# Attention scores computed twice, with keys down for the exponential, and a guard pass on GpSimd

**Trace summary.** The page is one execution under the profiler, slowest core; times in us unless marked ns, Lnnn a source line. Parts: engine busy times, 40 slices in busy tenths (PEclk is TensorE's granted clock), DMA queues, the critical chain, the costliest instruction groups (busy, mean ns, idle before and its releaser), DMA issues.

```text
span 2087.1 us, 37565 instructions
## 1 busy us (share of the span) xinstructions
PE 1891.4 (91%) x12842; PEld 1671.0 (80%) x12842; DVE 1246.6 (60%) x2494; ACT 688.8 (33%) x1317; POOL 335.7 (16%) x541
## 2 busy tenths in 40 slices
PE   3878888887399989999999899899999999999998
PEld 3766666666288978998999799799989988999998
DVE  3998899898277575445444544544454454444444
ACT  2666666765322212222222222222222222222222
POOL 4343544443300031002000200200020011000000
PEclk9999999999599999999999999999999999999999
DMA  4656556563100111001000100000010000000000
GB/s 91 85 89 92 75 89 92 78 89 51 51 3 0 41 41 41 0 0 41 1 0 1 42 0 0 29 12 0 0 42 0 0 1 1 0 0 11 21 20 31
DMA packets 80590, 65.90 MB, mean 32 GB/s; under 512 B 38664, under 2 KB 75632, under 8 KB 78448
## 3 DMA queue, kind: packets, MB, share of 16 engines
q1 hardware_dynamic: 80496, 64.66, 16.9%
HBM read 30.98 MB, written 8.39 MB: 19 GB/s over the span
## 4 chain that ended last, share of the span: by engine, by line
PE 67%; DVE 3%; issue 1%; ACT 0%; DVEq 0%; ACTq 0%
PE psum L994 34%; PE psum L981 33%; DVE h_hi L883 1%; DVE h_lo L885 1%; ACT h_raw L817 0%; DVE stage L937 0%; PE psum L1021 0%; PE psum L1041 0%; DVE x L893 0%; DVE w_lo L857 0%; ACT w_hi L809 0%; DVE x L959 0%; PE psum L1031 0%; DVE bit L931 0%; DVE tried L933 0%
## 5 line engine op out<-in xcount | busy, mean ns | idle before, releaser
L817 ACT ACTIVATE h_raw<-psum,b 128x512 f32<-128x512 f32 x512 | 351.8, 687 | 1145.1 <-PE psum L981 1145.1
L883 DVE CAST h_hi<-h_raw 128x512 fp32r<-128x512 f32 x512 | 245.7, 480 | 694.7 <-ACT h_raw L817 690.8
L994 PE MATMUL psum<-w_hi,h_hi 128*128 128x256 f32 x2048 | 581.9, 284 | 38.6 <-DVE h_lo L885 36.4
L994 PE MATMUL psum<-w_hi,h_lo 128*128 128x256 f32 x2048 | 579.3, 283 | 0.0
L994 PE MATMUL psum<-w_lo,h_hi 128*128 128x256 f32 x2048 | 579.0, 283 | 0.0
L994 PEld LDWEIGHTS psum<-w_hi,h_hi 128*128 128x128 f32 x2048 | 389.0, 190 | 68.2 <-DVE h_lo L885 42.5
L981 PE MATMUL psum<-x2T_hi,w_hi 128*128 (+1 forms) x1024 | 411.8, 402 | 9.1 <-DVE w_lo L857 4.9
L994 PEld LDWEIGHTS psum<-w_lo,h_hi 128*128 128x128 f32 x2048 | 395.4, 193 | 18.7
L981 PE MATMUL psum<-x2T_lo,w_hi 128*128 (+1 forms) x1024 | 407.1, 398 | 0.0
L885 DVE TENSOR_TENSOR h_lo<-h_raw,h_hi 128x512 fp32r<-128x512 f32 x512 | 393.0, 768 | 17.7
L981 PE MATMUL psum<-x2T_hi,w_lo 128*128 (+1 forms) x1024 | 400.8, 391 | 0.0
(11 more groups left out here) (142 smaller groups left out, 1461.7 us busy)
## 6 DMA issues: line engine op xcount, KB each, us to landing
q_stk<-q_hi SPq DMA_DIRECT2D x64, 128.0 KB, 4.2
k_stk<-k_hi SPq DMA_DIRECT2D x64, 128.0 KB, 4.9
stage<-in_w1T SPq DMA_DIRECT2D x8, 1024.0 KB, 4.8
stage<-in_w2T SPq DMA_DIRECT2D x8, 1024.0 KB, 6.8
x<-in_x SPq DMA_DIRECT2D x16, 256.0 KB, 2.7
ctx_raw<-in_ctxT SPq DMA_DIRECT2D x16, 256.0 KB, 3.5
k_stk<-k_lo SPq DMA_DIRECT2D x32, 128.0 KB, 5.0
q_stk<-q_lo SPq DMA_DIRECT2D x32, 128.0 KB, 5.5
```

The source lines that it names most:

```text
L817: act.activation(h_raw[j % 2][:], h_bank[j % HB], ACT.Gelu_apprx_tanh, bias=b1_now[s][:, j:j + 1]).then_inc(gelu_done, 1)
L883: dve.tensor_copy(h_hi[j % HN][:], h_raw[j % 2][:]).then_inc(h_hi_done, 1)
L994: last = pe.matmul(y_bank[y][:, c, :], a[j % HN][:, tok], m[s][:, j, :], start=(j == 0 and i == 0 and c % 2 == 0), stop=(j == JC - 1 and i ...
```

**Starting point.**

| what | us |
|---|---|
| median of 3 runs (2084.38 to 2129.05) | 2087.05 |
| the profiled execution's own time, and its span | 2087.1 |
| TensorE busy | 1891.4 (91%) |
| VectorE busy | 1246.6 (60%) |
| ScalarE busy | 688.8 (33%) |
| GpSimd busy | 335.7 (16%) |
| first and last start of an exponential (L350) | 42.1, 524.9 |
| last logits copied, end of attention (L524) | 565.2 |
| experts stage, to the end | about 1,520 |

**Task.**

```python
q, k, v = norm(x) @ Wq.T + bq, ctx @ Wk.T + bk, ctx @ Wv.T + bv      # per head
qk = where(isnan(qk), -inf, q @ k.T)
attn = softmax(qk); attn = where(isnan(attn), 0, attn); v = where(isnan(v), 0, v)
x = x + norm(attn @ v + norm(x)) * gamma + beta
# then 8 experts of width 1024 on all tokens, each gated by its logit
# if that logit is at or above the 6144th smallest one:
x = x + sum_e gate_e * (gelu(norm(x) @ w1[e].T + b1[e]) @ w2[e].T + b2[e])
```

**Modification.** The scores are computed twice. Once with queries down the partitions, for the maxima alone, one batch ahead. The negated maxima are split in a high and a low part on GpSimd, transposed on TensorE, kept by ScalarE and stacked by a DMA as two more rows of the contraction beside two rows of ones. The second computation has keys down the partitions and gives scores minus maxima; ScalarE takes the exponential of a whole head, 128x512, straight into the tile from which TensorE multiplies by v. There is no transpose of probabilities and no copy of them on VectorE. A pass of GpSimd in place over each head's tile takes NaN away, with two operations (min with 3e38, max with 0); the two passes over v have two operations now as well. The product with v is turned by a VectorE transpose, and goes to token order without a trip through memory. The q and k stacks of both halves of the heads share one buffer, with a second one for the next batch, and the pipeline starts one batch earlier.

```diff
+    HALF, PARTS, MAX_ROW = P // 2, 3 * DH, 3 * DH
...
-    PROBS = 2
-    probs = [sb(f"probs{i}", [P, TB, S]) for i in range(PROBS)]
...
+    max_parts = [sb(f"max_parts{h}", [P, TB, 2, UH]) for h in range(2)]
+    max_rows = [sb(f"max_rows{h}", [2 * UH, S], F32R) for h in range(2)]
...
-        def store_z(b, h):
-            wait(sp, z_ready, 2 * b + h + 1)
-            alone(sp, sp_passed)
-            sp.dma_start(io["z_rows"][col(2 * b + h)].rearrange("o h p x -> p (o h) x"),
-                         z[h][:].rearrange("p h c d -> p h (c d)")).then_inc(z_stored[h], 16)
-
-        def load_z(b, h):
-            wait(sp, u_ready, b)
-            alone(sp, sp_passed)
-            wait(sp, z_stored[h], 16 * (b + 1))
-            alone(sp, sp_passed)
-            sp.dma_start(t[:, h, :], io["z_rows"][col(2 * b + h)].rearrange("o h (r s) x -> (o h r) (s x)", s=DH // TB)).then_inc(t_loaded, 16)
...
+        def stack_max(n, par, h):
+
+            wait(sp, max_rows_ready, 2 * n + h + 1)
+            at = HALF * h + MAX_ROW
+            sp.dma_start(q_stk[par][at:at + 2, :, :].bitcast(F32), max_rows[h][:].bitcast(F32)).then_inc(max_stacked[h], 16)
...
+        def guard(b, h, k):
+            wait(pool, exp_done, head(b, h, k) + 1)
+            alone(pool, pool_passed)
+            pool.tensor_scalar(probsT[k], probsT[k], HUGE, 0.0, ALU.min, ALU.max).then_inc(probsT_ready, 1)
+
+        def split_max(b, h):
+            unit = 2 * b + h
+            wait(pool, max_done, head(b, h, UH))
+            wait(pool, max_full, unit - 1)
+            alone(pool, pool_passed)
+            of = neg_max[:, UH * h:UH * (h + 1), :].rearrange("p j c -> p c j")
+            pool.tensor_copy(max_parts[h][:, :, 0, :].bitcast(F32R), of).then_inc(max_hi_done, 1)
+            wait(pool, max_hi_done, unit + 1)
+            pool.tensor_tensor(max_parts[h][:, :, 1, :], of, max_parts[h][:, :, 0, :], ALU.subtract).then_inc(max_split, 1)
...
+                        pool.tensor_scalar(v_pos[:], v_raw[:], HUGE, 0.0, ALU.min, ALU.max).then_inc(v_pos_done, 1)
...
+                        pool.tensor_scalar(v_raw[:], v_raw[:], 0.0, -HUGE, ALU.min, ALU.max).then_inc(v_pos_done, 1)
...
-        def exp(b, h, j):
-            g = head(b, h, j)
-            wait(act, max_done, g + 1)
-            wait(act, probsT_full, g - PROBS + 1)
-            for c in range(TB):
-                k = UH * h + j
-                last = act.activation(probs[j % PROBS][:, c, :], scores[SCORE_BANK[k]][:, c, :], ACT.Exp, bias=neg_max[:, k, c:c + 1])
-            last.then_inc(exp_done, 1)
+        def exp(b, h, k):
+            wait(act, turned_full, head(b, h, k) + 1)
+            wait(act, pv_full, 2 * (2 * b + h) - 1 + k // 4)
+            act.activation(probsT[k], turned[TURNED[UH * h + k]], ACT.Exp).then_inc(exp_done, 1)
+
+        def keep_max(b, h):
+            unit = 2 * b + h
+            wait(act, max_full, unit + 1)
+            wait(act, max_stacked[h], 16 * b)
+            act.activation(max_rows[h][:], back[0:2 * UH, 0, :], ACT.Copy).then_inc(max_rows_ready, 1)
...
-        def minus_max(at):
-            wait(dve, s_full, head(*at) + 1)
-            k = UH * at[1] + at[2]
-            dve.tensor_reduce(neg_max[:, k, :], scores[SCORE_BANK[k]], AX_X, ALU.max, negate=True).then_inc(max_done, 1)
-
-        def keep_turned(b, h, j):
-
-            wait(dve, probsT_full, head(b, h, j) + 1)
-            wait(dve, pv_full, 2 * (2 * b + h) + j // 4 - 1)
-            dve.tensor_scalar(probsT[j], turned[j % 2], 0.0, None, ALU.max).then_inc(probsT_ready, 1)
+        def minus_max(b, h, k):
+            if k == 0:
+                wait(dve, max_split, 2 * (b - 1) + h + 1)
+            wait(dve, rows_full, head(b, h, k) + 1)
+            dve.tensor_reduce(neg_max[:, UH * h + HEAD[k], :], rows[k % 2], AX_X, ALU.max, negate=True).then_inc(max_done, 1)
...
-        def norm_z(b, h):
+        def turn_z(b, h):
 
             unit = 2 * b + h
-            wait(dve, z_full, unit + 1)
-            zz = back.rearrange("p c (h v) -> p c h v", v=VP)
-            dve.tensor_scalar(z_sum[:], zz[:, :, :, DH], 1e-30, None, ALU.max).then_inc(z_sum_done, 1)
+            wait(dve, pv_full, 2 * unit + 2)
+            wait(dve, z_ready, unit)
+            dve.transpose(zz[:].rearrange("p l v -> p (l v)"), pv.rearrange("p g (r l) -> p l g r", l=DH)).then_inc(z_turned, 1)
+
+        def sum_z(b, h):
+            unit = 2 * b + h
+            wait(dve, z_turned, unit + 1)
+            dve.tensor_scalar(z_sum[:], zz[:, :, DH], 1e-30, None, ALU.max).then_inc(z_sum_done, 1)
             wait(dve, z_sum_done, unit + 1)
             dve.reciprocal(z_inv[:], z_sum[:]).then_inc(z_inv_done, 1)
+
+        def norm_z(b, par, h):
+            unit = 2 * b + h
             wait(dve, z_inv_done, unit + 1)
-            wait(dve, z_stored[h], 16 * b)
-            for c in range(TB):
-                last = dve.tensor_tensor(z[h][:, :, c, :], zz[:, c, :, 0:DH], z_inv[:, c, :].unsqueeze(2).to_broadcast([P, UH, DH]), ALU.mult)
-            last.then_inc(z_ready, 1)
+            wait(dve, u_ready, b - 1)
+            dve.tensor_tensor(t[par][:, h, :].rearrange("p (l d) -> p l d", l=DH), zz[:, :, 0:DH],
+                              z_inv[:].unsqueeze(2).to_broadcast([P, DH, DH]), ALU.mult).then_inc(z_ready, 1)
...
+        def score_rows(par, h, k, c):
+
+            at = HALF * h
+            return pe.matmul(rows[k % 2][:, c, :], q_stk[par][at:at + PARTS, HEAD[k], c * P:(c + 1) * P],
+                             k_stk[par][at:at + PARTS, HEAD[k], :], start=True, stop=True)
+
+        def score_turned(par, h, k, c):
+
+            at = HALF * h
+            return pe.matmul(turned[TURNED[UH * h + k]][:, c, :], k_stk[par][at:at + MAX_ROW + 2, HEAD[k], c * P:(c + 1) * P],
+                             q_stk[par][at:at + MAX_ROW + 2, HEAD[k], :], start=True, stop=True)
...
-        def turn_probs(b, h, j):
-            wait(pe, exp_done, head(b, h, j) + 1)
-            wait(pe, probsT_ready, head(b, h, j) - 1)
-            for c in range(TB):
-                for i in range(TB):
-                    last = pe.transpose(turned[j % 2][:, c, i * P:(i + 1) * P], probs[j % PROBS][:, i, c * P:(c + 1) * P], ident[:])
-            last.then_inc(probsT_full, 1)
...
+        def turn_max(b, h):
+            wait(pe, max_split, 2 * b + h + 1)
             for c in range(TB):
-                for g in range(2):
-                    last = pe.transpose(back[:, c, g * P:(g + 1) * P], zT[:, g, :].rearrange("p (q c) -> p c q", c=TB)[:, c, :], ident[:])
-            last.then_inc(z_full, 1)
-
-        def body(b, live):
-            p, p2, p3, n = b - 1, b - 2, b - 3, b + 1
+                last = pe.matmul(back[0:2 * UH, 0, c * P:(c + 1) * P], max_parts[h][:, c, :, :].rearrange("p s j -> p (s j)"), ident[:],
+                                 start=True, stop=True)
+            last.then_inc(max_full, 1)
```

More of the change, by code:

```diff
@@ L72, in attention, with wide @@
     gate_lo = sb("gate_lo", [P, KC, P], F32R)
-    gamma = sb("gamma", [P, TB, D])
-    beta = sb("beta", [P, TB, D])
-    bv = sb("bv", [P, TB, D])
+    gamma, beta, bv = sb("gamma", [P, D]), sb("beta", [P, D]), sb("bv", [P, D])
     bq = sb("bq", [P, KC])
     bk = sb("bk", [P, KC])
+    def wide(row):
+        return row[:].unsqueeze(1).to_broadcast([P, TB, D])
     ctx_raw = sb("ctx_raw", [P, KC, S])
@@ L115, in attention @@
     rstd_x, shift_x = sb("rstd_x", [P, TILES]), sb("shift_x", [P, TILES])
[L120 to L123, removed]
+    HEAD = (0, 2, 4, 6, 1, 3, 5, 7)
+    rows = [psum[:, i, :].rearrange("p (c k) -> p c k", c=TB) for i in range(2)]
+    TURNED = (0, 1, 2, 0, 1, 2, 0, 1, 2, 0, 1, 2, 0, 1, 2, 1)
+    TURNED_AGO = tuple(next(d for d in range(1, HEADS) if TURNED[k - d] == TURNED[k]) for k in range(HEADS))
+    turned = [psum[:, 2 + i, :].rearrange("p (c q) -> p c q", c=TB) for i in range(3)]
     pv = psum[:, 5, :].rearrange("p (g q) -> p g q", g=2)
@@ L138, in attention @@
[L138 to L141, removed]
+    exp_done, xT_hi_ready, qk_hi_ready, xres_ready, u_ready, xhat2_ready, xhat_ready, x2T_hi_ready, lgT_ready, max_rows_ready = (sem(n) for n in (
+        "exp_done", "xT_hi_ready", "qk_hi_ready", "xres_ready", "u_ready", "xhat2_ready", "xhat_ready", "x2T_hi_ready", "lgT_ready", "max_rows_ready"))
@@ L143, in attention @@
     x_in = io["x"].rearrange("b (t p) d -> p (b t) d", p=P)
-    FIRST, LAST = -2, B + 2
-    AHEAD_S, AHEAD_MAX = 3, 2
+    FIRST, LAST = -3, B + 2
+    LOOP_FROM, LOOP_TO = 3, B - 3
+    AHEAD_T = 2
     def over_batches(eng, body):
         def end(b):
-            body(b, lambda k: 0 <= b + k < B)
-        for b in range(FIRST, 4):
+            body(b, b % 2, lambda k: 0 <= b + k < B)
+        for b in range(FIRST, LOOP_FROM):
             end(b)
-        with eng.Fori(4, B - 2) as b:
-            body(b, lambda k: True)
-        for b in range(B - 2, LAST + 1):
+        with eng.Fori(0, (LOOP_TO - LOOP_FROM) // 2) as i:
```

(223 more changed lines are left out.)

265 lines of the change are left out of this document (72 added, 193 removed).

**Outcome.** Change in run time: +5.4%.

The changed kernel takes 2199.11 us (median of 4 runs, 2197.63 to 2200.04) against 2086.39 us for the kernel before: 1.0539 times as long, 95% interval 1.0524 to 1.0555. It is slower by 113 us. Of the four runs of the kernel before one fell in a slower state of the chip (2129.05 us); the others took 2084.38 to 2087.05 us.

What follows compares the result with a forecast made beforehand. GpSimd was to bound attention at 26.7 us a batch, where VectorE had set 30.2: 3.5 us x 16 = 56 us saved, about 10 us given back to warm-up, 2087 - 56 + 10, about 2041 us; 8 in 10 between 2000 and 2200 us.

Steps and rivals of the forecast that it cites:

- the one slow outcome that was worked out: Attention: two-operation GpSimd pass costs 1.49 us, GpSimd needs 41.5 us a batch, kernel 2278 us; slower by over 2%: 0.27.
- VectorE leaves the limit: Attention: without the probability copy (10.9 us a batch), with z transposes (about 1.5 us), VectorE falls to some 18 us a batch.
- The guard's cost: Attention, GpSimd: a two-operation pass of 128x512 takes 0.62 us, near a cast; 18 such passes make 11.2 us a batch.
- ScalarE and TensorE: neither becomes the limit: Attention: TensorE loses 64 transposes, gains 32 score matmuls; ScalarE goes from 32 half-size to 16 double-size exponentials; neither limits.
- GpSimd becomes the limit; with a few waits, 26.7 us a batch: Attention: GpSimd's other work 14.7 us plus 11.2 us of two-operation passes, 26 us a batch, 26.7 us with waits.
- One more warm-up turn: Start of the attention pipeline: one more turn gives back about 10 us of the 56 us saved.

**Why the prediction was wrong.**

The change removes VectorE's limit, as forecast, but what it puts in its place is not GpSimd. The main cause of the 113 us is split between two things that the prediction did not cost. First, the score matmuls work over 48 and 50 rows of the array where they had 128. With constant tiles as their operands, the kernel took 2197.0 us over those few rows and 2149.8 us over 128: 47 us. Second, ScalarE stands up to 5.2 us a batch before it writes the high parts of q and k for the second half of the heads (the tiles q_hi and k_hi), since transfers still read them with the first half's parts; with a second pair of tiles alone the kernel took 2153.8 us, 45 us less. With both it took 2101.6 us. The 13 to 15 us left to the kernel before (2088.2 us in the same series, 2086.4 us in the first) are about the longer start less a shorter tail, below. The measured time lies just inside the stated range of 2000 to 2200 us, but the change was forecast to be faster and is slower; that it lies inside is luck, since the one slow outcome that was worked out had another cause.

- **VectorE leaves the limit: right, its load a little low.** Its busy time in 22 to 540 us fell from 443.9 to 288.4 us, and the transposes of z cost 0.71 us each, 1.4 us a batch, as against 1.5 us in the sum. Over the 16 batches it is busy for 341.6 us, 21.3 a batch, where the forecast had 18.
- **The guard's cost: right.** The two-operation pass of 128x512 on GpSimd took 0.61 us by itself and 0.65 us on average, against 0.62 us assumed from a cast (0.61 us) and from passes on 128x6 (0.20 us with two operations, 0.25 with one). The 1.49 us of the one-operation form, taken as the slow outcome, did not come. The v passes fell from 1.49 to 0.61 us by the second operation.
- **"ScalarE and TensorE: neither becomes the limit": the step that failed.** It counted matmuls, 64 transposes less and 32 scores more, as if all cost alike and ran at the same clock. TensorE did 2480 matmuls in 22 to 540 us where it had done 3496, in the same 415.9 us, at a mean clock of 0.70 in place of 0.93. With 128-row scores and all else equal it was 0.88. From 22 us to the end of attention TensorE was busy for 423.0 us with 3521 matmuls before and for 500.6 us with 2989 after: from 26.4 to 31.3 us a batch.
- **"GpSimd becomes the limit; with a few waits, 26.7 us a batch": wrong.** The batch took 35.8 us. GpSimd was not the limit: with the guard cut to one column, the kernel took 2193.7 us, 5 us less. The sum took the largest engine's work and added 0.7 us; it did not follow the order in which ScalarE must write tiles that transfers read. Even with both causes removed a batch took 480.7 / 16 = 30.0 us, with no engine over 75% busy (TensorE 297.9 of 400 us, GpSimd 286.7). What remained there were waits of in-order engines for each other, such as ScalarE for the projections, 69.8 us in 300. No run took these away one by one. So of the 158 us between forecast and measurement, 97.5 us go to the two causes, about 53 us to these waits (30.0 in place of 26.7 us a batch), whose causes stay open, and some 10 us to the start.
- **One more warm-up turn, 10 us: too small.** The first exponential starts 25.5 us later (67.6 against 42.1 us). The end of attention is 5.0 us shorter without the trip of z through memory, so the net cost is 20.5 us.
- **The forecast of the other side had the wrong cause**: it had GpSimd at 1.49 us a pass and 2278 us.

How the few rows cost time: within a run of one kind, the matmuls of 256 columns start 0.12 us apart at full clock with 48 rows as with 128, and 0.21 us apart at half clock (the lower of the clock's two levels, 1.2 of 2.4 GHz). Where 128 rows give way to 48 it is 0.21 us at full clock, and the next score may be late too. The same 0.21 us stand in the kernel before ahead of an attention product of 128 rows and 32 columns (263.07 to 263.28 us). The Trainium skill, TensorEngine Tiling (Array Packing), Key Properties, says that changing the tiling mode drains TensorE. If a matmul that fits in half the rows runs in another mode than a full one, which no trace names, each change between the two is such a drain, and the trace agrees in direction.

In the kernel before, whose scores work over 128 rows of which 80 are zeros, cutting these zeros cost 51 us with the clock at 0.89 in place of 0.93. There two changes for each of 16 heads a batch, at 0.34 us a head at full clock, are enough for all of it (0.34 x 256 is 87 us of TensorE's time, part of which it had idle). In the changed kernel the scores stand in longer runs, so there are fewer changes (210 between few rows and 128 in 100 to 500 us, 19 a batch, against 383, 31 a batch, in the kernel before with the rows cut), and more of it can be the clock. The two parts of the 47 us were not measured apart.

The Trainium skill, TensorE: Matmul & The Clock Gate, HAM oscillation — how this bites in real kernels, ties the fall of the clock to idle gaps of TensorE. The traces agree in part. At 279.8 us the clock was at half behind a gap of 3.28 us, and each of its 20 falls in 200 to 500 us of the changed kernel stands in a gap of 1.2 us or more or shortly behind one. But the gaps alone do not make the low clock. With 128 rows of constant tiles a wait of 5.5 us a batch stayed, and the clock fell once a batch, in that wait, 8 times in the same stretch; it was at half for 55 us, against 177 in the changed kernel. With a second pair of tiles and few rows TensorE waited 2.2 us at most, and the clock fell 14 times and was at half for 160 us. And where matmuls of 128 rows were added between those of 48, the clock came back and fell again while TensorE was busy all the time (a stretch, busy time of each engine, then the clock behind the last bracket):

```profile
core 0: us, PE busy (x) PEld busy (x) DVE busy (x) ACT busy (x) POOL busy (x), PEclk, DMA share, GB/s
282.00:284.00 2.00, 2.00 (x9) 1.33 (x9) 1.39 (x2) 0.69 (x2) 1.89 (x3) 1.00 0.05 16
286.00:288.00 2.00, 2.00 (x6) 1.33 (x6) 1.28 (x4) 0.83 (x2) 1.70 (x3) 0.50 0.04 8
298.00:300.00 2.00, 2.00 (x11) 1.21 (x10) 0.81 (x2) 1.81 (x4) 0.36 (x1) 1.00 0.00 0
302.00:304.00 2.00, 2.00 (x15) 1.09 (x18) 1.34 (x3) 0.00 (x0) 1.28 (x7) 0.50 0.00 0
```

The measurement decides: in these runs the low clock goes with the few rows and their changes more than with the gaps.

**What to carry to other kernels.**

In these runs cutting zero rows from a contraction saved no TensorE time, and cost some wherever such matmuls stood between full ones: 51 us for 512 of them in an otherwise unchanged kernel. Cost a matmul by its neighbours and its clock, not by its count. When work is moved off the engine that is full, follow the new order of each in-order engine once through a batch, above all where it rewrites a tile that a transfer reads: here such a wait cost 45 us, and a second pair of tiles bought it back. That it grew because the distance fell from six heads to three is read from the order of the code; no run put the six back.

**What the runs showed of the hardware that was not expected.**

- A full-row matmul set between two of 48 rows costs 0.37 us, (2426.46 - 2235.7) / 512, more than the same with 48 rows, the lower clock included.
- TensorE busy without a gap for 10 us was at half clock (0.50 and 0.52), over scores of 48 and 50 rows, attention products of 32 columns and four transposes.
- With full-row matmuls set between those of 48 rows, the clock fell from 1.00 to 0.50 twice in 276 to 308 us with TensorE busy throughout.
- On GpSimd, a pass of 128x512 with two operations takes 0.61 us, with one 1.49 us.
- A two-tensor pass of VectorE on 128x512 in SBUF, the residual sum, took 1.55 us in the median of 16 in the kernel after (0.68 to 1.76), and 0.68 us before, while GpSimd was less busy. No run looked into why.
